# Self-attention scores of a decoder layer: two products on 128 rows become three products on two row tiles of 64 rows

## The chip, the cores and the metric

The kernel runs on one core of one Trainium2 chip. The metric is device time in microseconds (us) of one execution, from its launch to its end on that core.

## The reference, cut to what matters

The program is one pre-norm decoder layer on x of 2 x 1024 x 512: self-attention with 16 heads of 64, cross-attention to 2 x 2048 tokens with 16 heads of 32, and a small feed-forward part. The change touches self-attention alone:

```python
q = jnp.einsum('bnd,ed->bne', x, Wq).reshape(b, n, H, DH).transpose(0, 2, 1, 3)
k = ...
v = ...
q = _l2norm(q) * q_scale
k = _l2norm(k) * k_scale
attn = jnp.einsum('bhid,bhjd->bhij', q, k) * DH ** (-0.5)
attn = jax.nn.softmax(attn, axis=-1)
out = jnp.einsum('bhij,bhjd->bhid', attn, v)
```

b is 2, n is 1024, H is 16, DH is 64; everything is float32.

## The kernel before, in words

TensorE multiplies float32 data in one of two ways here: on operands declared F32R ("round") one instruction per product, on plain F32 operands two instructions per product. Where accuracy matters and F32R is used, a value is held as a high part (the value rounded to F32R) and a low part (the rest), and the product of two values is made of several products of parts.

`self_attention` works through 16 units: a unit u is one pair of heads (PAIRS = 8) for one of the two batch entries. While unit u is attended to, the queries, keys and values of unit u+1 are made. The order of the work is written out by hand on each engine (`body` in each of the five blocks). For one unit, with key tiles j = 1 to 7 of 128 keys each, TensorE runs:

- `scores(u, j)`: for each of the two heads h a tile of 128 keys x 1024 queries, in `sc_ps[h]` (two banks of PSUM). Each head's keys and queries stand stacked on 128 partitions: `kh_st` holds the high part of the keys twice (rows 0 to 63 and 64 to 127), `kl_st` the low part twice, `q_st` the high part of the queries on one half of the rows and the low part on the other. One matmul with `kh_st` and one with `kl_st` give all four products of parts; that is 2 heads x 2 stacks x 2 halves of the queries = 8 matmuls of 128 rows, 128 columns and 512 moving columns (L463).
- `values(u, j-1)`: probabilities times values, 4 matmuls in plain F32, so 8 instructions, on column tiles of 64 (L474).
- between them, for unit u+1: `project` for two token tiles (24 matmuls, L436 to L438) behind `values` at j = 1 and 2 and ahead of `values` at j = 4; `turn` (8 transposes, L447) at j = 3 and 5.

At the end of the unit stand `scores(u+1, 0)`, `values(u, 7)`, two more token tiles of `project` for unit u+2, and `sums` (L489). A score step is thus run 8 times a unit, 128 times in all.

What comes out of `turn` stands in `m_ps` with both heads on 128 partitions (head 0 on rows 0 to 63, head 1 on 64 to 127). ScalarE's `high` (L553) scales and rounds it into the stacks, one instruction for each head, VectorE's `low` (L653) subtracts and writes the low parts, again one for each head; both run once for queries and once for keys, on 512 tokens at a time. SyncE's `duplicate` (L350 to L357) then copies the keys' parts to the other 64 rows with 4 DMAs. `project` for token tiles 6 and 7 at j = 4 waits for `low` of the first 512 tokens, since it writes the same `m_ps`:

```python
                    else:
                        pe.wait_ge(s_lo, 8 * v + 4)
```

ScalarE takes the exponential of a whole score tile (`exps`, L563), VectorE adds the probabilities up over the key tiles (`add`, L666 and L669), and `scores` of tile j waits for `exps` of tile j-1 of the same `sc_ps`. POOL takes the roots for the norms (L409), of which VectorE's `normalise` makes the unit vectors that `turn` transposes.

The cross-attention behind it has its score matmuls on four row tiles of 32 rows, in plain F32 (L1366).

Of the kernel before, what the change touches and what calls it, by code (L numbers as in the profile page):

```python
# [6 lines left out]
P = 128  # L7
# [29 lines left out]
def words(ap):  # L37

    return ap.bitcast(F32)
# [107 lines left out]
def self_attention(nc, sem, x, wqkv, qk_scale, attnT_dram, sum1_dram, ident, ones, ones_block, s_const,  # L147
                   scratch, flags, flag):
    with ExitStack() as outer:
# [148 lines left out]
        with ExitStack() as inner:  # L298
# [17 lines left out]
            psum_acc = [[sb(f"pacc{i}{h}", [P, N]) for h in range(2)] for i in range(2)]  # L316
# [3 lines left out]
            sc_ps = [inner.enter_context(nc.psum_tensor(f"sc_ps{h}", [P, N], F32)) for h in range(2)]  # L320
# [13 lines left out]
            s_dup = sem("a_dup")  # L334
# [14 lines left out]
            def _(sp):  # L349
                def duplicate(v, par, k):  # L350

                    cols = slice(k * HALF, (k + 1) * HALF)
                    sp.wait_ge(s_hi, 8 * v + 4 * k + 4)
                    sp.wait_ge(s_lo, 8 * v + 4 * k + 4)
                    for st in (kh_st, kl_st):
                        sp.dma_start(words(st[par][0][64:128, cols]), words(st[par][0][0:64, cols])).then_inc(s_dup, 16)
                        sp.dma_start(words(st[par][1][0:64, cols]), words(st[par][1][64:128, cols])).then_inc(s_dup, 16)  # L357

# [11 lines left out]
                def body(p, first, last):  # L370
                    u = 2 * p
                    duplicate(u + 1, 1, 0)
                    duplicate(u + 1, 1, 1)
# [4 lines left out]
                    if not last:  # L378

                        load_next(p)  # L380
                        duplicate(u + 2, 0, 0)
                        duplicate(u + 2, 0, 1)
# [9 lines left out]
                duplicate(0, 0, 0)  # L392
                duplicate(0, 0, 1)
# [22 lines left out]
            def _(pe):  # L416
                def project(v, par, p, b, t, first=False):

                    m = m_ps[t % 2]
                    if t in (0, 1):  # L420
# [3 lines left out]
                        if not first:  # L424
                            pe.wait_ge(s_lo, 8 * v)
# [6 lines left out]
                    else:  # L432
                        pe.wait_ge(s_lo, 8 * v + 4)
# [1580 lines left out]
```

## Time and profile before

| | us |
|---|---|
| median of 3 runs (2152.52 to 2160.02) | 2155.25 |
| the profiled execution | 2157.45 |
| its span, first to last instruction | 2155.4 |
| PE (TensorE matmul) busy | 1895.3 (88%) |
| DVE (VectorE) busy | 1315.1 (61%) |
| ACT (ScalarE) busy | 1144.9 (53%) |
| POOL busy | 205.2 (10%) |
| granted TensorE clock, mean | 0.948 |

The profile gives for each engine when its instructions ran and what ended the idle time before them. Matmuls overlap their neighbours, so the duration of one matmul says less than the distance between the starts of two; the prediction works with starts. PEld is the loading of weights, which has rows of its own.

### The profile page before, as it was taken

To read this page: it belongs to the slowest core of one execution; us is meant where nothing else is said; L and a number is where in the kernel's file an instruction comes from. 1 tells how busy PE (TensorE), PEld (TensorE's weight loads), DVE (VectorE), ACT (ScalarE), POOL (GpSimd) and SP (SyncE) were. 2 spreads that over 40 slices of the span, in tenths; PEclk is the share of its full clock that TensorE was granted. 3 is DMA by queue.
4 is the path that set the end of the run, shared out by engine and by line. 5 is a ranking of instruction groups with operands and counts; after the bars stand their busy time and mean duration, and the time that the engine had idled before them with its cause. 6 is when DMAs were issued, how large, how long until landed. Compare 5 with 4: busy or idle time off the path is not lost. (4 is left out here: it accounts for less than half of the span.)

```text
span 2155.4 us, 30606 instructions
## 1 busy us (share of the span) xinstructions
PE 1895.3 (88%) x10304; PEld 1064.3 (49%) x10304; DVE 1315.1 (61%) x1548; ACT 1144.9 (53%) x1443; POOL 205.2 (10%) x115
## 2 busy tenths in 40 slices
PE   5799999999999999869984887999999999997654
PEld 4566666666666666357763666222222222221532
DVE  6355555555555555544433643688787787876685
ACT  3355555555555555433331212788777787875222
POOL 1111111111111111000001520000000000000321
PEclk8799999999999999979997899999999999999787
DMA  3011111111111111057779752210110110100621
GB/s 108 20 45 30 45 30 44 29 46 33 47 30 44 29 44 30 31 202 249 249 240 190 189 134 82 95 55 6 60 55 11 55 55 24 41 6 25 170 77 59
DMA packets 102064, 162.34 MB, mean 75 GB/s; under 512 B 11088, under 2 KB 57168, under 8 KB 99920
## 3 DMA queue, kind: packets, MB, share of 16 engines
q1 hardware_dynamic: 101968, 161.02, 25.1%
q8 instruction: 65, 1.06, 0.2%
q14 instruction: 31, 0.25, 0.0%
HBM read 101.74 MB, written 42.47 MB: 67 GB/s over the span
## 5 line engine op out<-in xcount | busy, mean ns | idle before, releaser
L1432 ACT ACTIVATE d_p<-d_sc 128x1024 f32<-128x1024 f32 x512 | 496.7, 1022 | 141.6 <-PE d_sc L1366 129.4
L1458 DVE TENSOR_TENSOR d_acc<-d_acc,d_p 128x1024 f32<-128x1024 f32 x384 | 443.3, 1220 | 89.3 <-ACT d_p L1432 88.3
L1366 PE MATMUL d_sc<-d_q,d_k 32*128 32x512 f32 x2048 | 334.7, 650 | 21.7 <-DMA d_q<-q_dram 8.4
L563 ACT ACTIVATE probs<-sc_ps 128x1024 f32<-128x1024 f32 x256 | 248.5, 1022 | 95.8 <-PE sc_ps L463 95.1
L1378 PE MATMUL d_ops<-d_p,d_v 128*32 128x512 f32 x2048 | 275.6, 610 | 1.2 <-ACT d_p L1432 1.2
L474 PE MATMUL o_ps<-probs,qkv 128*64 128x512 f32 x1024 | 247.7, 605 | 0.0
L669 DVE TENSOR_TENSOR pacc<-pacc,probs 128x1024 f32<-128x1024 f32 x192 | 226.4, 1220 | 33.4 <-ACT probs L563 33.0
L1366 PEld LDWEIGHTS d_sc<-d_q,d_k 32*128 32x128 f32 x2048 | 113.9, 185 | 244.5 <-ACT d_p L1432 125.2
L436 PE MATMUL m_ps<-w_hi,xnT_hi 128*128 128x384 f32 x512 | 181.3, 354 | 37.6 <-DVE kl_st L653 33.1
L629 DVE TENSOR_REDUCE ss<-sq 128x8 f32<-128x512 f32 x64 | 43.9, 686 | 263.2 <-ACT qkv L544 263.2
L543 ACT ACTIVATE sq<-m_ps 128x256 f32<-128x256 f32 x128 | 49.3, 385 | 240.7 <-PE m_ps L438 240.7
L438 PE MATMUL m_ps<-w_hi,xnT_lo 128*128 128x384 f32 x512 | 174.6, 341 | 0.0
L437 PE MATMUL m_ps<-w_lo,xnT_hi 128*128 128x384 f32 x512 | 174.5, 341 | 0.0
L409 POOL TENSOR_TENSOR nrm<-ss,half 128x8 f32<-128x8 f32 x64 | 104.9, 1640 | 717.6 <-DVE ss L629 717.6
L463 PE MATMUL sc_ps<-q_st,kh_st 128*128 128x512 f32 x512 | 169.6, 412 | 2.4 <-DMA kl_st<-kl_st 0.5
L463 PE MATMUL sc_ps<-q_st,kl_st 128*128 128x512 f32 x512 | 159.9, 393 | 0.0
L1378 PEld LDWEIGHTS d_ops<-d_p,d_v 128*32 128x32 f32 x2048 | 40.5, 108 | 198.9 <-ACT d_p L1432 159.9
L436 PEld LDWEIGHTS m_ps<-w_hi,xnT_hi 128*128 128x128 f32 x512 | 98.6, 193 | 80.6 <-issue 43.9
L463 PEld LDWEIGHTS sc_ps<-q_st,kh_st 128*128 128x128 f32 x512 | 88.2, 188 | 69.1 <-ACT probs L563 29.6
L474 PEld LDWEIGHTS o_ps<-probs,qkv 128*64 128x64 f32 x1024 | 62.2, 136 | 117.8 <-issue 117.5
L463 PEld LDWEIGHTS sc_ps<-q_st,kl_st 128*128 128x128 f32 x512 | 96.1, 188 | 22.5
L437 PEld LDWEIGHTS m_ps<-w_lo,xnT_hi 128*128 128x128 f32 x512 | 98.7, 193 | 0.0
(173 smaller groups left out, 2402.3 us busy)
## 6 DMA issues: line engine op xcount, KB each, us to landing
c_mask<-mask SPq DMA_DIRECT2D x34, 512.0 KB, 5.1
c_raw<-ctxT SPq DMA_DIRECT2D x10, 1024.0 KB, 7.4
kh_st<-kh_st SPq DMA_DIRECT2D x64, 128.0 KB, 2.3
kl_st<-kl_st SPq DMA_DIRECT2D x64, 128.0 KB, 2.4
attnT_dram<-o_sb SPq DMA_DIRECT2D x16, 512.0 KB, 2.7
k_dram<-c_k SPq DMA_DIRECT2D x32, 256.0 KB, 7.4
v_dram<-c_v SPq DMA_DIRECT2D x32, 256.0 KB, 4.3
boraw<-attnT_dram SPq DMA_DIRECT2D x8, 1024.0 KB, 18.7
```

The lines of the kernel that those rows point to most:

```text
L409: pool.tensor_tensor(nrm[:, k % 2, :], ss[:, k % 2, :], half8[:], ALU.pow).then_inc(s_nrm, 1)
L436: pe.matmul(m[:, 0:W3], xnT_hi[:, c, tok], w_hi[:, c, :], start=(c == 0), stop=False)
L437: pe.matmul(m[:, 0:W3], xnT_hi[:, c, tok], w_lo[:, c, :], start=False, stop=False)
L438: last = pe.matmul(m[:, 0:W3], xnT_lo[:, c, tok], w_hi[:, c, :], start=False, stop=(c == DC - 1))
L463: last = pe.matmul(sc_ps[h][:, q], k_st[par][h][:, keys], q_st[par][h][:, q], start=(st == 0), stop=(st == 1))
L474: last = pe.matmul(o_ps[64 * h:64 * h + 64, q], qkv[par][:, j, 2 * P + 64 * h:2 * P + 64 * h + 64], probs[j % 2][h][:, q], start=(j == 0), ...
L563: act.activation(probs[j % 2][h][:], sc_ps[h][:], ACT.Exp, scale=DH ** -0.5).then_inc(s_pr, 1)
L669: dve.tensor_tensor(acc[:], acc[:], probs[j % 2][h][:], ALU.add).then_inc(s_acc, 1)
L1366: last = pe.matmul(sc_ps[q % NS][:, h * HALF:(h + 1) * HALF], k_sb[par][own, j * P:(j + 1) * P], q_sb[par][own, f * HALF:(f + 1) * HALF], ...
L1378: last = pe.matmul(o_ps[32 * h:32 * h + 32, :], v_sb[par][:, j, 32 * h:32 * h + 32], probs[s % NP][:, h * HALF:(h + 1) * HALF], start=(j = ...
L1432: act.activation(probs[s % NP][:, pair * 2 * HALF:(pair + 1) * 2 * HALF], sc_ps[q % NS][:], ACT.Exp, scale=DK ** -0.5).then_inc(s_pr, 1)
L1458: dve.tensor_tensor(acc[f][:, cols], acc[f][:, cols], probs[s % NP][:, cols], ALU.add).then_inc(s_acc, 1)
```

## The change

The high and the low parts of queries and keys are each held once, both heads on 128 partitions (`q_hi`, `q_lo`, `k_hi`, `k_lo`); `high` and `low` work on 128 rows with one instruction for both heads, and `duplicate` goes away. The scores are three products of parts in place of four (low times low is left out), and each product is made on the 64 rows of one head. A score tile `sc_ps[f]` now holds one half of the queries (f) for both heads, head h in its bank h. `probs` and `psum_acc` follow that layout, and the semaphores count one increment where there were two. The number of exponentials, additions, values and projections does not change.

```diff
-            q_st = [[sb(f"q_st{i}{h}", [P, N], F32R) for h in range(2)] for i in range(2)]
-            kh_st = [[sb(f"kh_st{i}{h}", [P, N], F32R) for h in range(2)] for i in range(2)]
-            kl_st = [[sb(f"kl_st{i}{h}", [P, N], F32R) for h in range(2)] for i in range(2)]
-            probs = [[sb(f"probs{i}{h}", [P, N]) for h in range(2)] for i in range(2)]
+            q_hi, q_lo, k_hi, k_lo = ([sb(f"{k}{i}", [P, N], F32R) for i in range(2)] for k in ("qhi", "qlo", "khi", "klo"))
+            probs = [[sb(f"probs{i}{f}", [P, 2 * HALF]) for f in range(NH)] for i in range(2)]
...
-                def duplicate(v, par, k):
-
-                    cols = slice(k * HALF, (k + 1) * HALF)
-                    sp.wait_ge(s_hi, 8 * v + 4 * k + 4)
-                    sp.wait_ge(s_lo, 8 * v + 4 * k + 4)
-                    for st in (kh_st, kl_st):
-                        sp.dma_start(words(st[par][0][64:128, cols]), words(st[par][0][0:64, cols])).then_inc(s_dup, 16)
-                        sp.dma_start(words(st[par][1][0:64, cols]), words(st[par][1][64:128, cols])).then_inc(s_dup, 16)
...
                     else:
-                        pe.wait_ge(s_lo, 8 * v + 4)
+                        pe.wait_ge(s_lo, 4 * v + 2)
...
                 def scores(u, par, j, first=False):
                     if j == 0:
-                        pe.wait_ge(s_hi, 8 * u + 8)
-                        pe.wait_ge(s_lo, 8 * u + 8)
-                        pe.wait_ge(s_dup, 128 * u + 128)
-                    for h in range(2):
+                        pe.wait_ge(s_hi, 4 * u + 4)
+                        pe.wait_ge(s_lo, 4 * u + 4)
+                    keys = slice(j * P, (j + 1) * P)
+                    for f in range(NH):
                         if not (first and j == 0):
-                            pe.wait_ge(s_pr, 16 * u + 2 * j + h - 1)
-                        keys = slice(j * P, (j + 1) * P)
-                        for st, k_st in enumerate((kh_st, kl_st)):
-                            for f in range(NH):
-                                q = slice(f * HALF, (f + 1) * HALF)
-                                last = pe.matmul(sc_ps[h][:, q], k_st[par][h][:, keys], q_st[par][h][:, q],
-                                                 start=(st == 0), stop=(st == 1))
+                            pe.wait_ge(s_pr, 16 * u + 2 * j + f - 1)
+                        q = slice(f * HALF, (f + 1) * HALF)
+                        for c, (k_st, q_st) in enumerate(((k_hi, q_hi), (k_hi, q_lo), (k_lo, q_hi))):
+                            for h in range(2):
+                                own = slice(64 * h, 64 * h + 64)
+                                last = pe.matmul(sc_ps[f][:, h * HALF:(h + 1) * HALF], k_st[par][own, keys],
+                                                 q_st[par][own, q], start=(c == 0), stop=(c == 2))
                         last.then_inc(s_sc, 1)
...
                 def high(v, par, p, k):
 
                     cols = slice(k * HALF, (k + 1) * HALF)
-                    for i, st in enumerate((q_st, kh_st)):
+                    for i, st in enumerate((q_hi, k_hi)):
                         act.wait_ge(s_tr, 4 * v + 2 * k + i + 1)
-                        for h in range(2):
-                            rows = slice(64 * h, 64 * h + 64)
-                            act.activation(st[par][h][rows, cols], m_ps[i][rows, :], ACT.Copy,
-                                           scale=scales[rows, i:i + 1]).then_inc(s_hi, 1)
+                        act.activation(st[par][:, cols], m_ps[i][:], ACT.Copy, scale=scales[:, i:i + 1]).then_inc(s_hi, 1)
...
                 def low(v, par, p, k):
 
                     cols = slice(k * HALF, (k + 1) * HALF)
-                    for i, (st, dst) in enumerate(((q_st, q_st), (kh_st, kl_st))):
-                        for h in range(2):
-                            rows = slice(64 * h, 64 * h + 64)
-                            to = slice(64 - 64 * h, 128 - 64 * h) if i == 0 else rows
-                            dve.wait_ge(s_hi, 8 * v + 4 * k + 2 * i + h + 1)
-                            dve.scalar_tensor_tensor(out=dst[par][h][to, cols], in0=m_ps[i][rows, :],
-                                                     scalar=scales[rows, i:i + 1],
-                                                     in1=st[par][h][rows, cols].bitcast(F32),
-                                                     op0=ALU.mult, op1=ALU.subtract).then_inc(s_lo, 1)
+                    for i, (hi, lo) in enumerate(((q_hi, q_lo), (k_hi, k_lo))):
+                        dve.wait_ge(s_hi, 4 * v + 2 * k + i + 1)
+                        dve.scalar_tensor_tensor(out=lo[par][:, cols], in0=m_ps[i][:], scalar=scales[:, i:i + 1],
+                                                 in1=hi[par][:, cols].bitcast(F32),
+                                                 op0=ALU.mult, op1=ALU.subtract).then_inc(s_lo, 1)
```

On TensorE, around `turn` at j = 3 and the score step of j = 4 in the steady loop, this stands before (L447 is `turn`, L463 the scores, L436 the first row of `project`):

```order
L474 MATMUL o_ps<-probs,qkv 64x512 x4
L443 ISA
L444 REGISTER_ALU
L447 MATMUL m_ps<-ident,qkv 128x128 x8
L458 REGISTER_ALU
L463 MATMUL sc_ps<-q_st,kh_st 128x512 x2
L463 MATMUL sc_ps<-q_st,kl_st 128x512 x2
L458 REGISTER_ALU
L463 MATMUL sc_ps<-q_st,kh_st 128x512 x2
L463 MATMUL sc_ps<-q_st,kl_st 128x512 x2
L436 MATMUL m_ps<-w_hi,xnT_hi 128x384
```

and this with the change (x2 is now the two heads, on rows 0 to 63 and 64 to 127; before, it was the two halves of the queries):

```order
L456 MATMUL o_ps<-probs,qkv 64x512 x4
L425 ISA
L426 REGISTER_ALU
L429 MATMUL m_ps<-ident,qkv 128x128 x8
L440 REGISTER_ALU
L445 MATMUL sc_ps<-qhi,khi 128x512 x2
L445 MATMUL sc_ps<-qlo,khi 128x512 x2
L445 MATMUL sc_ps<-qhi,klo 128x512 x2
L440 REGISTER_ALU
L445 MATMUL sc_ps<-qhi,khi 128x512 x2
L445 MATMUL sc_ps<-qlo,khi 128x512 x2
L445 MATMUL sc_ps<-qhi,klo 128x512 x2
```

Nothing else moved there: 8 score matmuls became 12, in the same place, and the wait between the two groups is where it was.

On VectorE, from `add` at j = 3 to `add` at j = 4, this stands before (L653 is `low`, L634 to L640 `normalise`):

```order
L669 TENSOR_TENSOR pacc<-pacc,probs 128x1024 x2
L653 SCALAR_TENSOR_TENSOR q_st<-m_ps,scales,q_st 64x512 x2
L653 SCALAR_TENSOR_TENSOR kl_st<-m_ps,scales,kh_st 64x512 x2
L634 TENSOR_SCALAR nmax<-nrm 128x8
L636 RECIPROCAL rn<-nmax 128x8
L640 TENSOR_TENSOR qkv<-qkv,rn 128x256 x2
L669 TENSOR_TENSOR pacc<-pacc,probs 128x1024 x2
```

and this with the change:

```order
L645 TENSOR_TENSOR pacc<-pacc,probs 128x1024 x2
L630 SCALAR_TENSOR_TENSOR qlo<-m_ps,scales,qhi 128x512
L630 SCALAR_TENSOR_TENSOR klo<-m_ps,scales,khi 128x512
L614 TENSOR_SCALAR nmax<-nrm 128x8
L616 RECIPROCAL rn<-nmax 128x8
L620 TENSOR_TENSOR qkv<-qkv,rn 128x256 x2
L645 TENSOR_TENSOR pacc<-pacc,probs 128x1024 x2
```

Four instructions on 64 rows became two on 128 rows; the order is the same.

## Rows read from the trace of the kernel before

**Rows 1.** Busy time of each engine in two stretches: self-attention, cross-attention (us).

```profile
core 0: us, PE busy (x) PEld busy (x) DVE busy (x) ACT busy (x) POOL busy (x), PEclk, DMA share, GB/s
230.00:340.00 110.00, 106.53 (x514) 69.40 (x514) 64.32 (x90) 62.95 (x92) 13.11 (x8) 1.00 0.14 37
...
1500.00:2000.00 500.00, 467.28 (x3416) 125.78 (x3412) 384.03 (x344) 377.18 (x389) 0.10 (x1) 0.98 0.10 38
```

**Rows 2.** Who waited for whom, 130 to 900 us: total, times, longest.

```profile
PE m_ps L436 <- DVE kl_st L653: 22.7, 14, 1.6
```

**Rows 3.** Groups by line, 130 to 900 us: busy and mean ns | idle before.

```profile
L563 ACT ACTIVATE probs<-sc_ps 128x1024 f32<-128x1024 f32 x240 | 232.9, 1022 | 90.7 <-PE sc_ps L463 90.0
L669 DVE TENSOR_TENSOR pacc<-pacc,probs 128x1024 f32<-128x1024 f32 x179 | 211.1, 1220 | 30.8 <-ACT probs L563 30.4
...
L653 DVE SCALAR_TENSOR_TENSOR q_st<-m_ps,scales,q_st 64x512 fp32r<-64x512 f32 x56 | 42.0, 750 | 13.4 <-ACT q_st L553 12.5
...
L553 ACT ACTIVATE q_st<-m_ps,scales 64x512 fp32r<-64x512 f32 x56 | 38.3, 684 | 38.0 <-PE m_ps L447 37.3
```

**Rows 4.** Timeline of PE, a score step between two value steps: start, length, count.

```profile
502.25 0.72 PE L463 MATMUL sc_ps<-q_st,kh_st 128*128 128x512 f32 x2
502.81 0.63 PE L463 MATMUL sc_ps<-q_st,kl_st 128*128 128x512 f32 x2
...
503.74 0.62 PE L463 MATMUL sc_ps<-q_st,kl_st 128*128 128x512 f32 x2
504.29 1.94 PE L474 MATMUL o_ps<-probs,qkv 128*64 128x512 f32 x8
```

**Rows 5.** Timeline of PE, the score step behind a projection.

```profile
474.87 0.63 PE L463 MATMUL sc_ps<-q_st,kh_st 128*128 128x512 f32 x2
...
476.82 1.94 PE L474 MATMUL o_ps<-probs,qkv 128*64 128x512 f32 x8
```

**Rows 6.** Timeline of the cross-attention's score step on four row tiles, PE.

```profile
1506.18 1.14 PE L1366 MATMUL d_sc<-d_q,d_k 32*128 32x512 f32 x8 [1.18 <-ACT d_p L1432]
1507.25 1.07 PE L1378 MATMUL d_ops<-d_p,d_v 128*32 128x512 f32 x8
```

**Rows 7.** Timeline of PEld: weight loads of that step and of a self-attention step.

```profile
502.59 0.42 PEld L463 LDWEIGHTS sc_ps<-q_st,kl_st 128*128 128x128 f32 x2
...
1506.18 0.31 PEld L1366 LDWEIGHTS d_sc<-d_q,d_k 32*128 32x128 f32 x8 [2.09 <-ACT d_p L1432]
```

**Rows 8.** Timeline of all engines, from turn at j = 3 to the projection.

```profile
478.69 1.09 PE L447 MATMUL m_ps<-ident,qkv 128*128 128x128 f32 x8
479.38 1.39 ACT L553 ACTIVATE q_st<-m_ps,scales 64x512 fp32r<-64x512 f32 x2 [1.31 <-PE m_ps L447]
...
479.54 0.70 PE L463 MATMUL sc_ps<-q_st,kh_st 128*128 128x512 f32 x2
...
480.10 1.53 DVE L653 SCALAR_TENSOR_TENSOR q_st<-m_ps,scales,q_st 64x512 fp32r<-64x512 f32 x2 [0.46 <-ACT q_st L553]
...
481.67 1.53 DVE L653 SCALAR_TENSOR_TENSOR kl_st<-m_ps,scales,kh_st 64x512 fp32r<-64x512 f32 x2
...
483.25 0.44 PE L436 MATMUL m_ps<-w_hi,xnT_hi 128*128 128x384 f32 x1 [1.62 <-DVE kl_st L653]
```

**Rows 9.** Groups of the whole span with 128 x 512 elements on ACT and DVE.

```profile
L1751 DVE SCALAR_TENSOR_TENSOR egsb<-erelu,ffn_small,egsb 128x512 f32<-128x512 f32 x28 | 37.6, 1344 | 2.9
...
L294 ACT ACTIVATE xnT_hi<-ln_tp 128x512 fp32r<-128x512 f32 x16 | 9.4, 597 | 21.4 <-PE ln_tp L283 21.3
```

**Rows 10.** Timeline of PE, the two projections before the first unit that wait.

```profile
61.52 0.69 PE L436 MATMUL m_ps<-w_hi,xnT_hi 128*128 128x384 f32 x1 [5.64 <-DVE kl_st L653]
...
78.31 0.66 PE L436 MATMUL m_ps<-w_hi,xnT_hi 128*128 128x384 f32 x1 [3.14 <-DVE kl_st L653]
```

**Rows 11.** Timeline, the end of normalise and the second turn behind it.

```profile
491.40 0.76 DVE L640 TENSOR_TENSOR qkv<-qkv,rn 128x256 f32<-128x256 f32 x2
...
493.42 1.09 PE L447 MATMUL m_ps<-ident,qkv 128*128 128x128 f32 x8
```

More of the change, by code:

```diff
@@ L310, in self_attention @@
             half8 = sb("half8", [P, 8])
-            q_st = [[sb(f"q_st{i}{h}", [P, N], F32R) for h in range(2)] for i in range(2)]
-            kh_st = [[sb(f"kh_st{i}{h}", [P, N], F32R) for h in range(2)] for i in range(2)]
-            kl_st = [[sb(f"kl_st{i}{h}", [P, N], F32R) for h in range(2)] for i in range(2)]
-            probs = [[sb(f"probs{i}{h}", [P, N]) for h in range(2)] for i in range(2)]
-            psum_acc = [[sb(f"pacc{i}{h}", [P, N]) for h in range(2)] for i in range(2)]
+            q_hi, q_lo, k_hi, k_lo = ([sb(f"{k}{i}", [P, N], F32R) for i in range(2)] for k in ("qhi", "qlo", "khi", "klo"))
+            probs = [[sb(f"probs{i}{f}", [P, 2 * HALF]) for f in range(NH)] for i in range(2)]
+            psum_acc = [[sb(f"pacc{i}{f}", [P, 2 * HALF]) for f in range(NH)] for i in range(2)]
             o_sb = sb("o_sb", [P, N])
             den_sb = sb("den_sb", [P, HALF])
-            sc_ps = [inner.enter_context(nc.psum_tensor(f"sc_ps{h}", [P, N], F32)) for h in range(2)]
+            sc_ps = [inner.enter_context(nc.psum_tensor(f"sc_ps{f}", [P, 2 * HALF], F32)) for f in range(NH)]
             o_ps = inner.enter_context(nc.psum_tensor("o_ps", [P, N], F32))
@@ L474, in values @@
                             last = pe.matmul(o_ps[64 * h:64 * h + 64, q],
-                                             qkv[par][:, j, 2 * P + 64 * h:2 * P + 64 * h + 64], probs[j % 2][h][:, q],
+                                             qkv[par][:, j, 2 * P + 64 * h:2 * P + 64 * h + 64],
+                                             probs[j % 2][f][:, h * HALF:(h + 1) * HALF],
                                              start=(j == 0), stop=(j == TT - 1), skip_group_check=True)
@@ L548, in high @@
                     cols = slice(k * HALF, (k + 1) * HALF)
-                    for i, st in enumerate((q_st, kh_st)):
+                    for i, st in enumerate((q_hi, k_hi)):
                         act.wait_ge(s_tr, 4 * v + 2 * k + i + 1)
-                        for h in range(2):
-                            rows = slice(64 * h, 64 * h + 64)
-                            act.activation(st[par][h][rows, cols], m_ps[i][rows, :], ACT.Copy,
-                                           scale=scales[rows, i:i + 1]).then_inc(s_hi, 1)
+                        act.activation(st[par][:, cols], m_ps[i][:], ACT.Copy, scale=scales[:, i:i + 1]).then_inc(s_hi, 1)
                 def exps(u, par, j, first=False):
-                    for h in range(2):
-                        act.wait_ge(s_sc, 16 * u + 2 * j + h + 1)
+                    for f in range(NH):
+                        act.wait_ge(s_sc, 16 * u + 2 * j + f + 1)
                         if not (first and j < 2):
                             act.wait_ge(s_pv, 8 * u + j - 1)
-                            act.wait_ge(s_acc, 14 * u + {0: -4, 1: -2, 2: 0, 3: 0}.get(j, 2 * (j - 3)) + h + 1)
-                        act.activation(probs[j % 2][h][:], sc_ps[h][:], ACT.Exp, scale=DH ** -0.5).then_inc(s_pr, 1)
+                            act.wait_ge(s_acc, 14 * u + {0: -4, 1: -2, 2: 0, 3: 0}.get(j, 2 * (j - 3)) + f + 1)
+                        act.activation(probs[j % 2][f][:], sc_ps[f][:], ACT.Exp, scale=DH ** -0.5).then_inc(s_pr, 1)
                 def collect(u, par, first=False):
@@ L665, in add @@
                                 dve.wait_ge(s_den, u - 1)
-                            dve.tensor_tensor(acc[:], probs[0][h][:], probs[1][h][:], ALU.add).then_inc(s_acc, 1)
+                            dve.tensor_tensor(acc[:], probs[0][f][:], probs[1][f][:], ALU.add).then_inc(s_acc, 1)
                         else:
-                            dve.wait_ge(s_acc, 14 * u + 2 * (j - 2) + h + 1)
-                            dve.tensor_tensor(acc[:], acc[:], probs[j % 2][h][:], ALU.add).then_inc(s_acc, 1)
+                            dve.wait_ge(s_acc, 14 * u + 2 * (j - 2) + f + 1)
+                            dve.tensor_tensor(acc[:], acc[:], probs[j % 2][f][:], ALU.add).then_inc(s_acc, 1)
                 def body(p, first, last):
```

22 lines of the change are left out of this document (7 added, 15 removed).

## The prediction

> **What bounds the kernel now.** I read the busy time by stretches first. [...] Next I read what PE waits for there: almost only one thing, the projection at j = 4 behind `low`, 14 times up to 1.6 us, 22.7 us in all [rows 2]. So two things count: how long PE works on a score step, and how long that one wait lasts. ACT's exponentials take 1022 ns and DVE's additions 1220 ns, two of each a step [rows 3], so 2.04 and 2.44 us for the nearly 4 us that PE gives to a score step and a value step. They have slack.
>
> **The score step.** Before, it takes 504.29 - 502.25 = 2.04 us [rows 4]. The first two matmuls take 0.56, two in the middle 0.47 (0.23 each), the last two 0.55 until the values start. That is 8 x 0.23, plus 0.11 at the entry and 0.09 at the exit. Both extras are the price of a change of the array's tiling: behind a projection, which has the same 128 x 128 tiling as the scores, the entry is missing, and the step takes 476.82 - 474.87 = 1.95 [rows 5].
>
> After, there are 12 matmuls in 6 rounds, a round being the two heads on rows 0 to 63 and 64 to 127. What a round takes no row shows, and it is the largest unknown. The nearest rows are the cross-attention's scores: 8 instructions on four row tiles take 1507.25 - 1506.18 = 1.07 us [rows 6]. [...] The step is then 6 x 0.23 + 0.11 + 0.09 = 1.58, with a hundredth or two for the second head 1.60.
>
> The new tiling also changes neighbours. Steps j = 1, 5, 7 and the next unit's 0 have a value step or `sums` ahead of them and pay entry and exit already: 0.45 each (2.04 in this row, a little more in others, less 1.60), 1.80 a unit. Steps j = 2, 3 and 6 stand behind a projection or `turn`, which now have to empty first: 1.95 - 1.60 - 0.09 = 0.26, say 0.27, in all 0.81.
>
> **The weight loads.** There are 12 in place of 8, one in each row tile for every round. Two loads of 128 x 128 are seen from 502.59 on, while the matmuls of 502.25 still run [rows 7]; the 8 row-tiled loads of the cross-attention are over within 0.31 us, where two full-row loads take 0.42. I cost them at nothing beyond the entry's 0.11; what covers them is the running round, and without that cover each round grows by 0.11.
> [...]
>
> **The step of j = 4.** From `turn` to the projection pass 483.25 - 478.69 = 4.56 us [rows 8]. The chain is ACT's `high` at 479.38, then four `low` of 0.75, from 480.10 to 483.20, each with its `high` ahead of it. After, `high` of the queries is ready at 480.07 (684 ns on 64 rows [rows 3]; a plain copy of 128 x 512 takes 597 [rows 9], so the rows cost nothing), `low` of the queries runs 480.10 to 480.86, that of the keys to 481.63, and the projection starts at 481.68: 1.57 saved. PE's own way is shorter (0.85 for `turn` [rows 8], 0.09, 1.60, so ready at 481.23), so a wait of 0.45 stays. The price of `low` on 128 x 512 is bounded by its 0.75 on 64 rows [rows 3] and by the same operation on 128 x 512 from SBUF, 1344 ns [rows 9]. I take 0.75, since operand and place are the same; at 1.34 the saving is 0.4.
>
> **What else goes or moves.** The `duplicate` DMAs, 8 a unit, leave SP's queue; only the weights' reload and the stores stand behind them, and PE has no wait on them worth a number. ACT and DVE each lose 4 instructions a unit (2.7 and 3.0 us) under PE's cover. What comes nearer: `normalise` ends at 492.16 and `turn` starts at 493.42 [rows 11]; PE gets there 0.45 sooner and still finds 0.8 us of slack. In the bare steps PE needs 1.60 + 1.87, more than DVE's 2.44, so nothing turns to DVE. Before the first unit two projections wait for `low` [rows 10]; each wait shrinks by the two `low` that go, 1.5, so 3.0.
>
> **The sum.** A unit saves 1.80 + 0.81 + 1.57 = 4.18, and 15 units 62.7. The last unit has no projections: 7 steps at 0.45, 3.15. With the 3.0 that is 68.9 us. From the profiled execution's 2157.45 this leaves 2088.6; that execution lay 2.2 above the median of the runs. I say **2088**. About 0.3%, 6.5 us, is what a measurement of this kernel can tell from no change.
>
> **Rivals.**
> - *The row tiles do not run side by side.* Two 64-row F32R tiles may be served one after the other, as no row shows them. A step is then 12 x 0.23 + 0.20 = 2.96: 0.91 more four times, 1.10 more three times, and at j = 4 still 0.66 less (0.94 + 2.96 against 4.56), so 6.3 a unit. 15 units, 6.4 for the last, less 3.0: 98 slower, **2255**. It turns from gain to loss where a round passes about 0.33: each 0.01 of a round costs 6.7 us. For it speaks that the total of streamed columns rises from 8 to 12; against it the cross-attention's 1.07. Chance 0.07.
> - *The loads are not hidden.* A round is 0.11 + 0.23 = 0.34, a step 2.13: 0.08 more four times, 0.27 more three times, 1.49 less at j = 4, so 0.36 saved a unit; with the first and last units 8 in all, **2150**. [...] The loads of rows 7 speak against. Chance 0.06.
> - *The clock.* The row-tiled cross-attention has a granted clock of 0.98 where this stage has 1.00 [rows 1]. If this stage fell to that, its 770 us would stretch by 2%, 14 us of the gain: **2103**. There PE is idle for 6.5% of the time and here would be for 1 to 3%, which speaks against. Chance 0.07.
> - *The change is not what it says.* The operands are 64-row slices at partitions 0 and 64, and the order of instructions shows 12 matmuls with 128 x 512 outputs. I leave it no chance of its own.
>
> **How the numbers follow.** The forecast has 0.80. Its own range is 0.21 to 0.245 for a round (13 down, 10 up) and 0 to 17 us for the price of `low`, hardly both at their end: about 2074 to 2112. The clock's case lies in it; the two others, with 0.13, lie outside. The range I give is 2072 to 2114. Faster by over 0.3%: forecast, clock and half to two thirds of the hidden-load case, 0.91; same 0.02; slower 0.07.
>
> **What would show it.** In the changed profile the distance from the first score matmul to the values is 1.6 us with 12 matmuls, and starts come in pairs a few ns apart, 0.23 between pairs. 2.1 would be the loads, 3.0 the tiles in a row. The projection's wait for `klo` is about 0.45, not 1.6; `low` on 128 x 512 is 0.75. PE's share in the stage stays over 95% and the clock at 1.00. What follows the self-attention keeps its length and starts some 69 us sooner. If a step takes 1.6 and the total is not shorter, a wait for `probs` or the sums of DVE has come into PE's row, and my account of slack is wrong.

## The result, and the profile after

| | before | changed |
|---|---|---|
| median, us | 2157.28 (4 runs) | 2075.69 (4 runs) |
| lowest to highest | 2152.52 to 2160.02 | 2072.63 to 2079.51 |
| the profiled execution, and its span | 2157.45, 2155.4 | 2076.75, 2075.0 |
| start of the first score step | 85.4 | 81.1 |
| last `sums` matmul, the end of self-attention on TensorE | 907.6 | 833.1 |
| from there to the end of the span | 1247.8 | 1241.8 |

The ratio is 0.9625, with a 95% interval of 0.9599 to 0.965: 81.6 us faster. The forecast was 2088. Of the 80.4 us between the two spans 74.5 lie in the self-attention and ahead of it; the other 6 lie behind it, in code that did not change.

The busy time by stretches of the changed kernel, with the columns of [rows 1]: PE went from 106.53 to 109.61 of 110 us, and the clock stayed at 1.00.

```profile
230.00:340.00 110.00, 109.61 (x633) 70.52 (x630) 61.34 (x90) 58.71 (x87) 16.12 (x10) 1.00 0.07 25
```

Who waited for whom, 130 to 830 us: the line of [rows 2] fell from 22.7 us to 2.7, and its longest wait from 1.6 to 0.2.

```profile
PE m_ps L418 <- DVE klo L630: 2.7, 14, 0.2
```

The groups of `low` (L630) and `high` (L534) in the same stretch, on 128 rows: 752 and 689 ns, where 64 rows took 750 and 684 [rows 3].

```profile
L630 DVE SCALAR_TENSOR_TENSOR qlo<-m_ps,scales,qhi 128x512 fp32r<-128x512 f32 x28 | 21.0, 752 | 3.6 <-ACT qhi L534 3.6
...
L534 ACT ACTIVATE qhi<-m_ps,scales 128x512 fp32r<-128x512 f32 x28 | 19.3, 689 | 30.7 <-PE m_ps L429 30.7
```

The queries' `low` takes DVE 21.0 us in 28 instructions where it took 42.0 in 56 [rows 3], and the idle time ahead of it fell from 13.4 us to 3.6. Here is the timeline of all engines from `turn` at j = 3 to the projection of j = 4, against [rows 8]:

```profile
490.67 1.10 PE L429 MATMUL m_ps<-ident,qkv 128*128 128x128 f32 x8
491.37 0.69 ACT L534 ACTIVATE qhi<-m_ps,scales 128x512 fp32r<-128x512 f32 x1 [1.07 <-PE m_ps L429]
...
491.70 0.50 PE L445 MATMUL sc_ps<-qhi,khi 64*128 64x512 f32 x2
...
492.03 0.40 PE L445 MATMUL sc_ps<-qlo,khi 64*128 64x512 f32 x2
...
492.09 0.75 DVE L630 SCALAR_TENSOR_TENSOR qlo<-m_ps,scales,qhi 128x512 fp32r<-128x512 f32 x1 [0.23 <-ACT qhi L534]
...
492.76 0.74 DVE L630 SCALAR_TENSOR_TENSOR klo<-m_ps,scales,khi 128x512 fp32r<-128x512 f32 x1
...
492.96 0.40 PE L445 MATMUL sc_ps<-qhi,klo 64*128 64x512 f32 x2
...
493.55 0.45 PE L418 MATMUL m_ps<-w_hi,xnT_hi 128*128 128x384 f32 x1 [0.19 <-DVE klo L630]
```

From `turn` to the projection pass 493.55 - 490.67 = 2.88 us, where it was 4.56. And this is PE's timeline of a score step between a projection and the values:

```profile
487.21 0.50 PE L445 MATMUL sc_ps<-qhi,khi 64*128 64x512 f32 x2
487.55 0.40 PE L445 MATMUL sc_ps<-qlo,khi 64*128 64x512 f32 x2
487.78 0.39 PE L445 MATMUL sc_ps<-qhi,klo 64*128 64x512 f32 x2
...
488.80 1.94 PE L456 MATMUL o_ps<-probs,qkv 128*64 128x512 f32 x8
```

Each of the three score lines is one round, two matmuls on two row tiles; the step has three more such rounds. The rounds start 0.34 and then 0.23 us apart, the 0.34 being entry and round, and the step takes 488.80 - 487.21 = 1.59 us with 12 matmuls, where 8 took 1.95 [rows 5].

A unit takes 48.51 us from one `sums` to the next, where it took 52.95. The 4.44 us come from here (the same steps of a unit in both traces, each from its start to the start of what follows):

| | before | changed | saved | forecast |
|---|---|---|---|---|
| steps j = 1, 5, 7 and the next unit's 0 | 8.21 | 6.37 | 1.84 | 1.80 |
| steps j = 2 and 3, with the projection ahead of each | 12.47 | 11.96 | 0.51 | 0.54 |
| `turn` and step j = 6 | 2.85 | 2.61 | 0.24 | 0.27 |
| `turn`, step and wait at j = 4 | 4.56 | 2.88 | 1.68 | 1.57 |
| wait ahead of the next unit's step 0 | 0.18 | 0 | 0.18 | put at nothing |

### The profile page after: what moved, and what is told of

It is laid out like the page before. It is cut to its first block and busy times, and to the rows that moved or that the text cites. A ratio compares the mean times of both kernels' runs of the same rounds, so it can differ in the third digit from the quotient of the medians.

```text
span 2075.0 us, 31315 instructions
## 1 busy us (share of the span) xinstructions
PE 1842.4 (89%) x10816; PEld 1013.9 (49%) x10816; DVE 1263.2 (61%) x1484; ACT 1097.1 (53%) x1379; POOL 205.3 (10%) x115
## 5 line engine op out<-in xcount | busy, mean ns | idle before, releaser
L543 ACT ACTIVATE probs<-sc_ps 128x1024 f32<-128x1024 f32 x256 | 248.3, 1022 | 93.7 <-PE sc_ps L445 80.4
L445 PE MATMUL sc_ps<-qhi,khi 64*128 64x512 f32 x512 | 115.1, 445 | 0.4 <-ACT probs L543 0.4
L445 PE MATMUL sc_ps<-qhi,klo 64*128 64x512 f32 x512 | 101.5, 390 | 0.0
L445 PE MATMUL sc_ps<-qlo,khi 64*128 64x512 f32 x512 | 101.3, 390 | 0.0
L420 PEld LDWEIGHTS m_ps<-w_hi,xnT_lo 128*128 128x128 f32 x512 | 98.3, 192 | 0.0
```

The lines of the kernel that those rows point to most:

```text
L420: last = pe.matmul(m[:, 0:W3], xnT_lo[:, c, tok], w_hi[:, c, :], start=False, stop=(c == DC - 1))
L445: last = pe.matmul(sc_ps[f][:, h * HALF:(h + 1) * HALF], k_st[par][own, keys], q_st[par][own, q], start=(c == 0), stop=(c == 2))
L543: act.activation(probs[j % 2][f][:], sc_ps[f][:], ACT.Exp, scale=DH ** -0.5).then_inc(s_pr, 1)
```

## The experiments

All times are compared with runs of the kernel before on the same chip, whose medians were 2152 to 2155 us. Where the document says "slower than the changed kernel", the changed kernel stands at 2075.7; the runs beside it were made on three chips, and the repetition below gave 2074.4 on one of them. Unit times are means over ten units of each profile.

### The fourth product put back

```diff
-                        for c, (k_st, q_st) in enumerate(((k_hi, q_hi), (k_hi, q_lo), (k_lo, q_hi))):
+                        for c, (k_st, q_st) in enumerate(((k_hi, q_hi), (k_hi, q_lo), (k_lo, q_hi), (k_lo, q_lo))):
...
-                                                 q_st[par][own, q], start=(c == 0), stop=(c == 2))
+                                                 q_st[par][own, q], start=(c == 0), stop=(c == 3))
```

> The changed kernel with the fourth product, low times low, put back: 16 score matmuls a step in 8 rounds of two row tiles, everything else as changed. My account (PE bounds the stage, a round of two row tiles costs 0.23 us): a step goes from 1.59 to 2.05 us; at j = 4 the wait of 0.19 us behind the low parts takes up a part, so 0.27 there. 7 x 0.46 + 0.27 = 3.5 us a unit, 15 units and 3.2 for the last: 56 us slower than the changed kernel, about 2131 us. Rival (the gain is mostly the shorter wait and the leaner high/low work, PE has room): under 20 us slower, about 2090.

Measured: 2129.21 us (2126.44 to 2136.75), ratio 0.9914 (0.9887 to 0.994), 53.5 us slower than the changed kernel; a unit takes 51.91 us, 3.40 more. PE's timeline of one step:

```profile
428.83 0.50 PE L445 MATMUL sc_ps<-qhi,khi 64*128 64x512 f32 x2
429.17 0.39 PE L445 MATMUL sc_ps<-qlo,khi 64*128 64x512 f32 x2
429.40 0.39 PE L445 MATMUL sc_ps<-qhi,klo 64*128 64x512 f32 x2
429.63 0.40 PE L445 MATMUL sc_ps<-qlo,klo 64*128 64x512 f32 x2
...
430.88 1.08 PE L456 MATMUL o_ps<-probs,qkv 128*64 128x512 f32 x4
```

Eight rounds, 2.05 us, each round 0.23. With the same four products as before the time still lies 23 us below the kernel before: that is what the rest of the change gives by itself. The product that was left out gives the larger part.

### High and low for each head apart

```diff
...
-                        act.activation(st[par][:, cols], m_ps[i][:], ACT.Copy, scale=scales[:, i:i + 1]).then_inc(s_hi, 1)
+                        for h in range(2):
+                            rows = slice(64 * h, 64 * h + 64)
+                            act.activation(st[par][rows, cols], m_ps[i][rows, :], ACT.Copy,
+                                           scale=scales[rows, i:i + 1]).then_inc(s_hi, 1)
...
+                        for h in range(2):
+                            rows = slice(64 * h, 64 * h + 64)
+                            dve.wait_ge(s_hi, 8 * v + 4 * k + 2 * i + h + 1)
+                            one = dve.scalar_tensor_tensor(out=lo[par][rows, cols], in0=m_ps[i][rows, :],
...
+                        one.then_inc(s_lo, 1)
```

> The changed kernel with high and low made for each head apart, on 64 rows, two instructions where the change has one; products and layout as changed. My account: an instruction on 64 rows costs what one on 128 rows does, so the low parts of the first 512 tokens are ready 1.65 us later and the projection at j = 4 waits 1.8 us instead of 0.19. 15 x 1.65 plus 3 before the first unit: 28 us slower than the changed kernel, about 2104 us. Rival (PE's row alone matters, ACT and DVE have slack): no difference, about 2076.

Measured: 2120.31 us (2117.41 to 2122.33), ratio 0.9866 (0.9838 to 0.9894), 44.6 us slower than the changed kernel. The rival is refuted, and the direction is right, but 28 was too small. The wait at j = 4 has the length that I gave it, 1.84. Behind it stands something I had not in the sum. Three rows by stretches (the columns of [rows 1]), one ahead of such a wait and two behind it:

```profile
463.00:469.10 6.10, 4.32 (x28) 2.21 (x24) 5.36 (x6) 4.92 (x8) 1.48 (x1) 1.00 0.00 0
469.16:472.50 3.34, 3.34 (x12) 3.34 (x13) 3.27 (x6) 0.94 (x2) 0.00 (x0) 0.58 0.00 0
472.50:475.10 2.60, 2.60 (x15) 2.35 (x13) 0.11 (x1) 0.77 (x2) 0.00 (x0) 0.89 0.00 0
```

and PE's timeline of the same place:

```profile
469.16 0.45 PE L418 MATMUL m_ps<-w_hi,xnT_hi 128*128 128x384 f32 x1 [1.84 <-DVE klo L635]
...
469.87 0.52 PE L418 MATMUL m_ps<-w_hi,xnT_hi 128*128 128x384 f32 x1
470.19 0.52 PE L419 MATMUL m_ps<-w_lo,xnT_hi 128*128 128x384 f32 x1
...
473.62 0.33 PE L419 MATMUL m_ps<-w_lo,xnT_hi 128*128 128x384 f32 x1
473.79 0.33 PE L420 MATMUL m_ps<-w_hi,xnT_lo 128*128 128x384 f32 x1
```

After 1.84 us of idleness the granted clock falls, to a mean of 0.58 over the next 3.3 us; from 470.00 to 472.50 it is 0.50. The matmuls start 0.32 us apart and later again 0.17, and the projection takes 5.94 us instead of 4.39. This happens behind 7 of the 15 waits (the projections that start at 110.96, 213.56, 366.62, 469.16, 571.72, 674.27 and 827.30 us), 11 us in all; in the kernel before, with a wait of 1.62 at the same place, none of the 15 projections shows it. The rest of the 45 us: 15 waits longer by 1.65 (25), a loss of 0.34 a unit ahead of and inside a later score step, which stands behind ACT's exponentials (5), and the first score step 3.9 us later.

### Both heads on one row tile

```diff
-                                own = slice(64 * h, 64 * h + 64)
+                                own = slice(0, 64)
```

> The changed kernel with both heads' score matmuls on rows 0 to 63 (head 1 computes with head 0's data): same count, shape and order of instructions, only the second row tile is not used. My account (the two tiles run side by side and that halves the step): the 12 matmuls follow one another at 0.23 us, a step takes 2.96 instead of 1.59; 7 x 1.37 + 1.1 a unit, so 170 us slower than the changed kernel, about 2246 us. Rival (a 64-row matmul is simply cheap, or the array pipelines any two): the step stays near 1.6 and the time near 2076.

Measured: 2242.95 us (2242.13 to 2245.84), ratio 1.0438 (1.0409 to 1.0467), 167 us slower than the changed kernel, where 170 were expected; a unit takes 59.15 us, 10.64 more (10.7 expected). PE's timeline of one score step in this run:

```profile
505.96 0.73 PE L445 MATMUL sc_ps<-qhi,khi 64*128 64x512 f32 x2
506.53 0.62 PE L445 MATMUL sc_ps<-qlo,khi 64*128 64x512 f32 x2
506.99 0.62 PE L445 MATMUL sc_ps<-qhi,klo 64*128 64x512 f32 x2
...
508.92 0.65 PE L456 MATMUL o_ps<-probs,qkv 128*64 128x512 f32 x2
```

Twelve matmuls of the same shape take 2.96 us: two starts now lie 0.46 apart where a round took 0.23. The second row tile alone makes the change a gain. Without it the change would have cost 90 us against the kernel before.

### Six matmuls on full rows

```diff
-                        for c, (k_st, q_st) in enumerate(((k_hi, q_hi), (k_hi, q_lo), (k_lo, q_hi))):
-                            for h in range(2):
-                                own = slice(64 * h, 64 * h + 64)
-                                last = pe.matmul(sc_ps[f][:, h * HALF:(h + 1) * HALF], k_st[par][own, keys],
-                                                 q_st[par][own, q], start=(c == 0), stop=(c == 2))
+                        for c, (k_st, q_st, h) in enumerate(((k_hi, q_hi, 0), (k_lo, q_hi, 0), (k_hi, q_lo, 1))):
+                            last = pe.matmul(sc_ps[f][:, h * HALF:(h + 1) * HALF], k_st[par][:, keys],
+                                             q_st[par][:, q], start=(c != 1), stop=(c != 0))
```

> The changed kernel with 6 score matmuls of 128 rows a step in place of 12 of 64 (the two heads' products are summed, so the scores are not the heads' own; each of the three products is made once for each half of the queries). Same streamed columns in 6 rounds, but the tiling is that of the projection and of turn. My account (a row-tiled round costs what a full-row round does, and each change of tiling costs 0.1 us at the exit and 0.11 at the entry): steps stay at 1.5 to 1.6 us, and three entries a unit get cheaper by 0.2 us: 10 us faster than the changed kernel, about 2066 us. Rival (row tiles cost extra in each round): 30 us faster or more.

Measured: 2068.37 us (2065.33 to 2072.95), ratio 0.9622 (0.9591 to 0.9653), 7 us faster than the changed kernel. The unit takes 47.88 us, 0.63 less, so 9.5 us over 15 units, as expected. PE's timeline in this run, the first three matmuls of a step:

```profile
433.72 0.40 PE L443 MATMUL sc_ps<-qhi,khi 128*128 128x512 f32 x1
433.95 0.40 PE L443 MATMUL sc_ps<-qhi,klo 128*128 128x512 f32 x1
434.19 0.40 PE L443 MATMUL sc_ps<-qlo,khi 128*128 128x512 f32 x1
```

One full-row matmul stands where a round of two stood, and the spacing is 0.23 in both. A row-tiled round costs nothing extra; what the row tiles cost is the change of tiling beside `turn` and the projection. Three such places give the 0.63. At the fourth, behind `turn` at j = 3, the wait for `klo` grows from 0.19 to 0.41 us and takes the gain back.

### Head 0's three products ahead of head 1's

```diff
-                        for c, (k_st, q_st) in enumerate(((k_hi, q_hi), (k_hi, q_lo), (k_lo, q_hi))):
-                            for h in range(2):
+                        for h in range(2):
+                            for c, (k_st, q_st) in enumerate(((k_hi, q_hi), (k_hi, q_lo), (k_lo, q_hi))):
```

> The changed kernel with the loop over the heads outside the loop over the three products: head 0's three matmuls, then head 1's three, for each half of the queries; nothing is left out. My account (matmuls start in program order, and one starts beside its forerunner only if that is on the other row tile): of 12 starts only 3 fall beside another tile's matmul, at the changes of head, so 9 rounds of 0.23 where there were 6. A step takes 2.27 us instead of 1.59; 7 x 0.68 + 0.41 a unit, 82 us slower than the changed kernel, about 2158 us. Rival 1 (the engine reorders freely): no difference, 2076. Rival 2 (no overlap unless the pair starts together): 12 rounds, about 2246.

Measured: 2075.78 us (2075.39 to 2077.69), ratio 0.9639 (0.9615 to 0.9664). My account missed by 82 us, and the first rival hit. PE's timeline in this run, the first half of a step:

```profile
478.90 0.50 PE L445 MATMUL sc_ps<-qhi,khi 64*128 64x512 f32 x2
479.25 0.40 PE L445 MATMUL sc_ps<-qlo,khi 64*128 64x512 f32 x2
479.48 0.40 PE L445 MATMUL sc_ps<-qhi,klo 64*128 64x512 f32 x2
```

In the program the three lines' first matmuls (head 0) now all stand ahead of their second ones (head 1). The trace shows them in pairs, as before the edit: head 1's first product starts some 10 ns after head 0's first, although two of head 0's matmuls stand between them.

### All six of head 0 ahead of all six of head 1

```diff
-                    for f in range(NH):
-                        if not (first and j == 0):
-                            pe.wait_ge(s_pr, 16 * u + 2 * j + f - 1)
...
+                    if not (first and j == 0):
+                        pe.wait_ge(s_pr, 16 * u + 2 * j)
+                    for h in range(2):
+                        own = slice(64 * h, 64 * h + 64)
+                        for f in range(NH):
...
```

> The changed kernel with all 6 score matmuls of head 0 ahead of all 6 of head 1, for both halves of the queries; TensorE waits for both exponentials of the step before ahead of the first. Nothing is left out. The run with head 0's three ahead of head 1's three showed pairs starting within 10 ns and a step of 1.6 us, against my account of a strict order of starts. New theory: each row tile has a row of its own and runs ahead of the other's as far as the instructions are fetched, here 6 matmuls and 6 loads deep: a step stays 1.6 us and the time 2076. Rival 1 (it can look ahead over three only): a step between 1.9 and 2.3, 2110 to 2160 us. Rival 2 (what remains strict shows here): 2.7 us and more a step, over 2200.

Measured: 2148.23 us (2143.47 to 2153.73), ratio 0.9976 (0.996 to 0.9993), 73 us slower than the changed kernel; the unit takes 52.79 us. It is the first rival. PE's timeline in this run, one whole step to the start of the values:

```profile
485.73 0.50 PE L445 MATMUL sc_ps<-qhi,khi 64*128 64x512 f32 x1
486.07 0.40 PE L445 MATMUL sc_ps<-qlo,khi 64*128 64x512 f32 x1
486.31 0.39 PE L445 MATMUL sc_ps<-qhi,klo 64*128 64x512 f32 x1
486.32 0.62 PE L445 MATMUL sc_ps<-qhi,khi 64*128 64x512 f32 x2
486.65 0.52 PE L445 MATMUL sc_ps<-qlo,khi 64*128 64x512 f32 x2
486.89 0.51 PE L445 MATMUL sc_ps<-qhi,klo 64*128 64x512 f32 x2
487.12 0.39 PE L445 MATMUL sc_ps<-qhi,khi 64*128 64x512 f32 x1
...
487.91 0.65 PE L457 MATMUL o_ps<-probs,qkv 128*64 128x512 f32 x2
```

The trace does not name the heads; I tell them apart by the order of the tiles' names. Head 0's first two matmuls run alone. Head 1's first starts at 486.32 (that line holds it and head 0's fourth), together with head 0's third, while head 0's fourth to sixth still wait. My reading, an estimate from this run and the one above, is a second row tile that is fed from a few matmuls ahead, and no further; how far exactly, no run shows. Head 1 starts 0.59 us late, and the step takes 2.18 us, 0.59 more than in the changed kernel. Three matmuls of the other tile in between did not hurt, six did.

### The copies back

```diff
...
+                def duplicate(v, par, k):
+                    cols = slice(k * HALF, (k + 1) * HALF)
+                    sp.wait_ge(s_hi, 4 * v + 2 * k + 2)
+                    sp.wait_ge(s_lo, 4 * v + 2 * k + 2)
+                    for n, st in enumerate((k_hi, k_lo)):
+                        for h in range(2):
+                            there, here = slice(64 - 64 * h, 128 - 64 * h), slice(64 * h, 64 * h + 64)
+                            sp.dma_start(words(spare[par][n][there, cols]), words(st[par][here, cols])).then_inc(s_dup, 16)
...
+                        pe.wait_ge(s_dup, 128 * u + 128)
```

> The changed kernel with the 8 copies a unit put back as DMAs of the same size (from the high and low parts of the keys into spare tiles that nobody reads), issued by SP at the same points, and with TensorE's wait for them ahead of the unit's first score step. My account (they lay under cover, and still do): within 4 us of the changed kernel, 2076. Rival (what else went with them, SP's queue or DMA traffic, was a part of the gain): 10 us slower or more.

Measured: 2072.8 us (2071.12 to 2077.61), ratio 0.962 (0.9596 to 0.9645). The unit takes 48.50 us, as without them, so in the changed kernel the copies are free. That does not carry over to the kernel before. The last copy takes some 2.35 us from its issue to its landing in both. Here it leaves 4.7 us after the second `turn` begins and lands after 7.0, while PE comes for the next unit's first score step after 7.9. In the kernel before, where `low` is ready later, this is the place in the timelines of SP's queue, ACT and the weight loads:

```profile
499.47 1.95 ACT L563 ACTIVATE probs<-sc_ps 128x1024 f32<-128x1024 f32 x2 [0.58 <-PE sc_ps L463]
499.79 0.60 SPq L357 DMA_DIRECT2D kl_st<-kl_st  x1
...
502.25 0.30 PEld L463 LDWEIGHTS sc_ps<-q_st,kh_st 128*128 128x128 f32 x2 [0.99 <-ACT probs L563]
```

The profile names ACT, but the exponentials end at 499.47 + 1.95 = 501.42. The last copy, issued at 499.79, lands at 502.13, and PE starts 0.12 us behind that, at 502.25. It does so in 12 of the 15 units, with the landing 8.71 and the start 8.83 us after `turn` begins, each within 0.03 us. In the first two and the last the start lies some 0.26 us behind the landing, and for the first two the profile names the copy itself (130 to 900 us):

```profile
PE sc_ps L463 <- DMA kl_st<-kl_st: 0.5, 2, 0.3
```

So the wait of 0.18 at the end of a unit in the kernel before was the copies', and their going saved it.

### The later projection, on both kernels

The edit, on the changed kernel and then on the kernel before:

```diff
...
-                            if nxt and j == 4:
-                                project(u + 1, 1 - b, pn, bn, 6)
-                                project(u + 1, 1 - b, pn, bn, 7)
                             values(u, b, j - 1, first and b == 0)
+                            if nxt and j == 4:
+                                project(u + 1, 1 - b, pn, bn, 6)
+                                project(u + 1, 1 - b, pn, bn, 7)
...
-                                if j == 5:
+                                if j == 6:
                                     turn(u + 1, 1 - b, 1)
...
```

On DVE and ACT the second `normalise`, `high` and `low` and the split of the next weights move one key tile later with it.

> The changed kernel with the projection of tiles 6 and 7 behind the values of j = 4 instead of ahead of them, and the second turn with its normalise, high and low one key tile later (j = 6, the weights' split at j = 7). My account: the last wait of 0.19 us a unit goes, the low parts of the second half are ready 2.9 us after turn begins and TensorE comes for them after 4.5: 3 us faster, 2073 us, too little to be told from no change; the profile should show no wait there. Rival (a new wait, for the exponentials or for the normalise chain, takes its place): 5 to 20 us slower.

Measured on the changed kernel: 2070.68 us (2064.3 to 2076.22, 5 runs), ratio 0.9612 (0.9586 to 0.9638). The unit takes 48.23 us, 0.28 less, and no wait of PE for `klo` is left. PE's timeline in this run shows the projection directly behind the values, without a wait:

```profile
488.83 1.94 PE L456 MATMUL o_ps<-probs,qkv 128*64 128x512 f32 x8
...
490.70 0.44 PE L418 MATMUL m_ps<-w_hi,xnT_hi 128*128 128x384 f32 x1
```

The interval covers the changed kernel's ratio, so the time alone does not tell the two apart; the trace does. Of the versions that compute the whole layer it has the lowest median.

> The kernel before, with that same reordering and nothing else. It asks whether the 1.6 us wait could have been had by order alone. My account: that wait goes (24 us), but the copies of the second half now start 4.5 us after turn begins and the last lands at about 8.8, while TensorE comes for them at 4.7: a new wait of some 4 us a unit, so 35 to 60 us slower than the kernel before, 2190 to 2215 us. Rival (the copies are hidden anyway, as they were in the order before): 24 us faster, 2131.

Measured on the kernel before: 2213.69 us (2209.14 to 2217.81), ratio 1.0283 (1.0254 to 1.0312), 59 us slower. Who waited for whom in this run, 130 to 900 us, PE's largest wait on the copies (total, times, longest):

```profile
PE sc_ps L463 <- DMA kl_st<-kl_st: 57.0, 14, 4.2
```

The timeline of SP's queue and of PE around one of them:

```profile
470.78 0.46 SPq L356 DMA_DIRECT2D kh_st<-kh_st  x1
...
472.57 0.60 SPq L357 DMA_DIRECT2D kl_st<-kl_st  x1
...
475.04 1.21 PE L463 MATMUL sc_ps<-q_st,kh_st 128*128 128x512 f32 x2 [4.05 <-DMA kl_st<-kl_st]
```

The four copies leave from 470.78 to 472.57, the last lands near 475, and PE stands for 4.05 us; behind that its matmuls start at the half clock (a granted clock of 0.50 from 475.04 to 477.00, and 1.21 us for two matmuls where 0.72 is usual [rows 4]), here behind every one of these waits. The start lies 0.12 us behind the landing, as at the end of a unit in the kernel before. So this order does not free the kernel before of its wait of 1.6 us without a longer one: the copies tied `turn` to its early place. In the changed kernel the same order is harmless, since the copies are gone.

### By head, with the later projection

The edit joins two that stand above, to the changed kernel: the `high` and `low` instructions for each head apart, and the two projections behind the values:

```diff
...
+                        for h in range(2):
+                            rows = slice(64 * h, 64 * h + 64)
...
                             values(u, b, j - 1, first and b == 0)
+                            if nxt and j == 4:
+                                project(u + 1, 1 - b, pn, bn, 6)
...
```

> High and low made for each head apart (the slow form, 44 us behind the changed kernel), together with the later projection and second turn. If those 44 us come through TensorE's wait at j = 4 (1.84 us, and behind five of the waits a projection at half clock, 1.55 us longer), they should nearly vanish with the wait: the low parts of the second half are ready 4.56 us after turn begins, TensorE comes after 4.48. About 2085 us. Rival (ACT and DVE's longer work costs by itself, by the waits between exponentials and sums): it stays over 2105.

Measured: 2091.66 us (2085.63 to 2096.02), ratio 0.9705 (0.9673 to 0.9737). That is 7 us above the 2085 expected. The self-attention ends at 841.9 us, against 877.7 with the early projection. With the early projection the slow form ended it 44.6 us later than the quick one (833.1 in the changed kernel), with the later projection 15.2 us later (826.7). So 29 of the 44.6 went with the wait: most of what slower `high` and `low` cost is that wait and the clock behind it (25 and 11 us above, 7 projections at half clock and not the 5 of the expectation). The 15 that stay are some 0.34 us a unit behind the exponentials, 4.5 us in all behind the weights' low parts, and 3.8 us ahead of the first step. The rival's time did not come, but its mechanism has a part in it.

### Both kernels again

No edit: the two kernels as they are, once more, each with a profile of its own.

> The changed kernel unaltered, beside the kernel before on the same chip. It asks how far the 81 us hold, of which I had 69 in the sum. Same ratio within 0.3%: 0.9625. In the profile the self-attention's end should again stand at 833 us, and the length of what follows says how much of the rest is chance (1238 to 1245 us in the profiles so far, 1248 in that of the kernel before).

> The kernel before unaltered, for a second profile. If what follows the self-attention is chance, its length falls between 1238 and 1248 us without any change; if the change shortened it (clock, fewer DMAs), it is 1248 again.

Measured: the changed kernel 2074.42 us (2071.24 to 2082.23), ratio 0.9636 (0.9603 to 0.9669); the kernel before 2155.49 (2147.84 to 2157.32), 0.9997 (0.998 to 1.0015). The changed kernel's self-attention ends at 833.0 (833.1 in the first profile), that of the kernel before at 905.0 (907.6), all of the difference ahead of its first score step (82.8 and 85.4). What follows takes 1238.1 us in the changed kernel (1241.8 in the first profile) and 1250.2 in the kernel before (1247.8). So it was not between 1238 and 1248, and by the test as I had written it, this speaks for a share of the change. Among the nine experiments on the changed kernel it took 1237.9 to 1247.4, and 1240.6 in the kernel before with the later projection, which still has the copies and the old score step. Its parts scatter without a pattern that I see: the output projection, for one, spans 145.6 to 158.8 us. The medians lean towards a true share too: the two kernels lie 81.6 us apart in the first comparison and 79 to 81 in this one, while the profiles have 74.5 and 72.0 up to the end of the self-attention. What would cause it no run shows, the second comparison's interval (71 to 86 us) also holds 72, and three profiles with the old score step against eleven without it cannot settle it. It stays open.

## Why the prediction was right

- **The bound.** Right. PE is busy for 106.53 of 110 us before [rows 1] and for 109.61 with the change, and every us by which a step changed came out in the unit, in both directions (3.40 for two rounds more a step, 10.64 for no second tile).
- **The round of 0.23.** Right, and it was the term that decided. It was my estimate, the distance between the starts of two full-row F32R matmuls; of row tiles I had only the cross-attention's, 8 matmuls in 1.07 us [rows 6]. The full-row run (0.23 for one full-row matmul) and the one-tile run (0.46 for two matmuls on the same tile) show it from both sides. The first rival's price, 2.96 a step, is what the one-tile run measured. The 0.21 at the low end of the range is a round that no run shows: in the changed kernel rounds start 0.22 to 0.24 us apart, 0.23 in the mean.
- **The weight loads at nothing.** Right: a round with two loads is as long as a full-row matmul with one, 0.23 us. The second rival had loads without cover and a round of 0.34; the two trace rows of loads [rows 7] spoke against it beforehand.
- **The changes of tiling.** Right to a few hundredths: 0.26 and 0.24 saved where 0.27 was forecast, and 0.63 a unit come back on full rows.
- **The wait at j = 4.** 1.68 saved for 1.57. `low` on 128 rows costs 0.75, as taken, but two of them in a row start 0.67 apart, since the end of one lies over the start of the next; the sum had 0.77. That gives most of the 0.11. The wait left is 0.19 and not 0.45: besides the 0.11, `turn` and the change of tiling behind it take 1.03 us (0.94 in the sum), and the profile counts the idle time only from the end of the last score matmul, 492.96 + 0.40.
- **What was missed.** 0.18 us a unit ahead of the next unit's first step, 2.7 in all. I had written of the copies that PE has no wait on them worth a number, and put them at nothing. That is the step that was off: PE started that step 0.12 us behind the landing of the last copy in 12 of 15 units, though the profile names ACT there. In the other direction too the cover is thinner than I wrote: the runs by head show ACT's and DVE's work on PE's path once it is longer.
- **Ahead of the first unit.** 4.3 us for 3.0. The two waits that the sum counted went from 5.64 and 3.14 [rows 10] to 3.83 and 1.66, 3.3 us. The second profile of the kernel before starts its first step 2.6 us sooner without any change, so the rest can be chance.
- **The sum.** 68.9 us forecast, 74.5 in the profile of the stage. The other 6 us of the span lie behind it, where nothing changed and nothing was forecast. The time of 2075.69 lies below the forecast by 12, and 3.7 above the low end of the range; only half of that 12 has a term of the sum behind it, and that the other half did not carry the time out of the range is luck.
- **The clock.** 1.00 throughout the stage; that rival did not come. The experiments show where it would have: behind 7 of 15 waits of 1.84 us and all 15 of 4.0 us and more, and behind none of 1.62.

## What to carry to other kernels

Where a contraction has 64 rows, two of them on the two row tiles cost as much here as one on 128 rows (0.23 us at 512 columns), even where each needs its own weights; so count rounds, not matmuls, and then look at what else is done at that tiling, because each change between tilings costs about 0.2 us here. Keep the matmuls of the two tiles close to each other in the program: three of one tile ahead of three of the other cost nothing here, six ahead of six 0.59 us a step. A short wait of the engine that sets the time can be worth more than its length: waits of 1.62 us had no fall of the clock behind them here, 7 of 15 of 1.84 us had one, which made the projection 1.55 us longer; and a copy or a small instruction that is under cover can still hold an order in place that costs something elsewhere. Where the profile puts a wait down to an instruction that had ended long before, look for the landing of a copy (here the instruction named had ended 0.83 us before the start, and the copy landed 0.12 us before it).

## What the runs showed of the hardware that I had not expected

The two row tiles do not keep the program's order between them. With head 0's three matmuls ahead of head 1's three, both heads' first ones start within some 10 ns, and the time does not change (2075.78 us); with six ahead of six, head 1 starts with head 0's third, 0.59 us late (2148.23 us). What follows for a semaphore on the last matmul of a group, when the tiles are out of step, was not tried.

The granted clock fell to 0.50 for some 3 us behind idle times of 1.84 us, in 7 of 15 units, and the projection there took 5.94 us in place of 4.39. Behind idle times of 1.62 us it fell in none of the 30 of two profiles.
